# A gated cross-attention block with a routed LoRA layer on eight cores: a new order of the first products, loads and side jobs

## The chip, the cores and the metric

The kernel runs on all 8 cores of one Trainium2 chip, one batch element to a core, with no traffic between cores. The metric is the device time of one execution in microseconds, which is that of the slowest core; lower is better.

## What is computed

```python
x = x + tanh(g_xattn) * cross_attention(layernorm(x), ctx)      # residual inside, too
x = x + tanh(g_ffn)   * lora_layer(layernorm(x))
# cross_attention: rmsnorm with weight, w_q on x, w_k and w_v on ctx,
#   32 heads of 128 on 128 queries and 128 keys, scores + position bias,
#   masked softmax, times values, w_out, plus its own input
# lora_layer: logits = x @ W_router.T ; top 2 of 8 experts, renormalised weights
#   W_base x + b_base + SCALING * sum over experts of weight * B (A x), rank 16
```

All arrays are fp32; a core has 128 tokens of width 512, and 128 context rows.

## The kernel before, in words

The program is written engine by engine, with semaphores set and awaited by hand, so the order of the instructions in each engine's function is the order in which it works.

The 32 heads are taken in 8 groups of 4. Each group needs four weight blocks of 1 MB: KEY, QUERY, VALUE and OUTPUT (`BLOCKS`, lines 33 to 36; the list ends with the last OUTPUT and the BASE weights). They go through a ring of 8 buffers in SBUF, `raw`. SyncE (SP) issues the loads in the order of the list (lines 231 to 245): the context, the first half of KEY 0, x, the second half of KEY 0, the small arrays, the mask, then QUERY 0, VALUE 0 and all others, each as soon as its buffer is free. With each VALUE block goes the position bias of the group (`load_bias`, line 219), which from group 2 on waits until GpSimd has made the masked bias of two groups earlier. With VALUE 1 goes the base bias (`BB_WITH = 1`).

TensorE's order is in lines 671 to 737. It opens with 8 products of zeros (`keep_clock(WARM_UP, ...)`), waits for the context and for the first half of KEY 0, and computes the keys of group 0 from whole fp32 operands (`stationary`, line 566). After three of the four chunks of that it transposes the normalised x (`XS_AT = 3`, lines 575 to 580). Then follow the queries of group 0, the first two chunks of the values (`values(0, (0, 1))`, line 605, whole fp32), the scores of the group (`score_products`, line 634) and the other two chunks of the values. From group 1 on values, outputs and the queries of the groups in `TURNED` use operands split into two fp32r halves, in three passes (`three_passes`, line 590). An fp32 product of the program shows as two records in the profile.

ScalarE makes the upper halves (`upper`, line 314), copies products out of PSUM (`copy`, line 324) and takes the exponentials (line 332). VectorE makes the lower halves (line 417), adds the masked bias to the scores, takes the maxima (`scores`, lines 437 to 446) and normalises (line 455). GpSimd makes the constants and row scalings at the start and the masked bias `bm`, position bias plus mask (`masked_bias`, line 261); `bm` has two buffers, so the one of group g waits until the scores of group g - 2 are taken. In group 1 GpSimd also joins the base bias: it scales `bb` by the gate and adds it to `acc` (lines 294 to 298), which VectorE needs at line 553.

The tail (lines 507 to 558 on VectorE) is a chain: residual sum, layer norm, transposes, LoRA and router product, routing on VectorE (lines 533 to 549), then a transpose of the weighted `hw` on TensorE in the midst of the base products (`HWT_AT`, line 731), its copy by ScalarE, the last two products (line 737) and the output.

Of the kernel before, what the change touches and what calls it, by code (L numbers as in the profile page):

```python
# [9 lines left out]
ALU = mybir.AluOpType  # L10
# [15 lines left out]
EPS = 1e-5  # L26
SCALING = 32 / R
MASKED = 1e30
WARM_UP = 8


KEY, QUERY, VALUE, OUTPUT, BASE = range(5)
# [9 lines left out]
QUARTERED = 3  # L42
# [24 lines left out]
def flamingo_block(nc, x, ctx_t, mask, small, bias, w_k, w_q, w_v, w_o, w_base, w_lora, w_up, b_base, out):  # L67
    weights = {KEY: w_k, QUERY: w_q, VALUE: w_v, OUTPUT: w_o}
    stack = ExitStack()
    with stack:  # L70
# [3 lines left out]
        def sem(name):  # L74
# [90 lines left out]
        x1t_ok, x1t_hi_ok, x1t_lo_ok = sem("x1t_ok"), sem("x1t_hi_ok"), sem("x1t_lo_ok")  # L165
        lora_ps, route, ratio_ok, hw_ok, hwt_ps, hwt_ok, y_ps, y_ok = [
            sem(n) for n in ("lora_ps", "route", "ratio_ok", "hw_ok", "hwt_ps", "hwt_ok", "y_ps", "y_ok")]
        bg_ok, acc_b_ok, x1b_ok, stored = sem("bg_ok"), sem("acc_b_ok"), sem("x1b_ok"), sem("stored")

        lnw, gate = small_sb[:, 0:DC], small_sb[:, DC:DC + 2]  # L170
        HWT_AT = 3
        XS_AT = 3
        BB_WITH = 1
        ROUTE_GAP = 2

        def cols(k):
# [24 lines left out]
        @block.sync  # L201
        def _(sp):
            def load(n):
                kind, g = BLOCKS[n]
                before = n - RAW_RING
                if before >= 0:
                    if before == AT[VALUE, 0]:

                        sp.wait_ge(block_used, before + 1)
                    elif before in SPLIT:  # L210

                        sp.wait_ge(lower_ok, split_count(before, PIECES[before] - 1))
                    else:

                        sp.wait_ge(block_used, before + 1)
                whole = w_base if kind == BASE else weights[kind][g]
                sp.dma_start(raw[:, n % RAW_RING, :, :], whole.rearrange("p (c n) -> p c n", n=W)).then_inc(raw_in[n % RAW_RING], 16)

            def load_bias(g):
                if g >= 2:  # L220

                    sp.wait_ge(bm_ok, g - 1)
                sp.dma_start(bias_sb[:, g % 2, :, :], bias[g, :, :, :]).then_inc(bias_in[g % 2], 16)

            def load_first_keys(half, done):

                own = slice(half * DC // 2, half * DC // 2 + DC // 2)
                src = w_k[0][:, W * own.start:W * own.stop].rearrange("p (c n) -> p c n", n=W)
                sp.dma_start(raw[:, 0, own, :], src).then_inc(done, 16)

            sp.dma_start(ctx_raw[:, :, :], ctx_t).then_inc(ctx_in, 16)
            load_first_keys(0, first_half_in)
            sp.dma_start(x_sb[:, :], x).then_inc(x_in, 16)
            load_first_keys(1, raw_in[0])
            sp.dma_start(small_sb[:, :], small).then_inc(small_in, 16)
            sp.dma_start(mask8[:, :], mask).then_inc(mask_in, 16)
            for n in range(1, len(BLOCKS)):
                load(n)
                kind, g = BLOCKS[n]
                if kind == VALUE:  # L240
                    load_bias(g)
                    if g == BB_WITH:
                        sp.dma_start(bb[:, :], b_base).then_inc(bb_in, 16)
            sp.dma_start(lora_w[:, :, :].rearrange("p c n -> p (c n)"), w_lora).then_inc(lora_in, 16)
            sp.dma_start(up_w[:, :], w_up).then_inc(up_in, 16)

            sp.wait_ge(y_ok, 1)
            sp.dma_start(out[:, HALVES[0]], y_sb[:, HALVES[0]]).then_inc(stored, 16)
            sp.wait_ge(stored, 16 * len(HALVES))

        @block.gpsimd
        def _(pool):
            steps = [0]

            def link(op, wait=True):
                op.then_inc(pool_step, 1)
                steps[0] += 1
                if wait:
                    pool.wait_ge(pool_step, steps[0])

            def masked_bias(g):
                pool.wait_ge(bias_in[g % 2], 16 * (g // 2) + 16)
                if g >= 2:

                    pool.wait_ge(scored, g - 1)
                spread = mneg[:, :].unsqueeze(1).to_broadcast([P, GH, P])
                pool.tensor_tensor(bm[:, g % 2, :, :], bias_sb[:, g % 2, :, :], spread, ALU.add).then_inc(bm_ok, 1)  # L267

            link(pool.memset(ident[:, :], 0.0))
            pool.affine_select(out=ident[:, :], in_=ident[:, :], compare_op=ALU.not_equal, fill=1.0,  # L270
                               base=0, pattern=[[-1, P]], channel_multiplier=1).then_inc(ident_ok, 1)
            for e in range(E):
                pool.memset(expert[:, e:e + 1], float(e)).then_inc(consts_ok, 1)
            link(pool.memset(half_pow[:, :], -0.5))


            pool.wait_ge(mv_ok, 1)
            mean, var = mv[:, 0:1], mv[:, 1:2]
            link(pool.tensor_scalar(scales[:, 0:1], var, EPS, 0.0, ALU.add, ALU.add), wait=False)
            link(pool.tensor_scalar(scales[:, 1:2], var, 1.0 + EPS, EPS * EPS, ALU.mult, ALU.add))  # L280
            pool.tensor_tensor(scales[:, :], scales[:, :], half_pow[:, :], ALU.pow).then_inc(scales_ok, 1)
            pool.wait_ge(scales_ok, 1)
            pool.wait_ge(tanh_ok, 1)
            link(pool.tensor_tensor(gated[:, 0:1], scales[:, 0:1], tg[:, 0:1], ALU.mult))
            link(pool.tensor_tensor(gated[:, 1:2], mean, gated[:, 0:1], ALU.mult))
            link(pool.tensor_scalar(gated[:, 1:2], gated[:, 1:2], -1.0, 0.0, ALU.mult, ALU.add))
            pool.tensor_scalar(gated[:, 0:1], gated[:, 0:1], 1.0, 0.0, ALU.add, ALU.add).then_inc(gated_ok, 1)
            pool.wait_ge(mask_in, 16)
            link(pool.tensor_scalar(mneg[:, :], mask8[:, :], -1.0, MASKED, ALU.add, ALU.mult))
            for g in range(G):  # L290
                masked_bias(g)
                if g == BB_WITH:

                    pool.wait_ge(bb_in, 16)
                    pool.wait_ge(acc_ok, 1)
                    pool.tensor_scalar(bb[:, :], bb[:, :], tg[:, 1:2], 0.0, ALU.mult, ALU.add).then_inc(bg_ok, 1)
                    pool.wait_ge(bg_ok, 1)
                    pool.tensor_tensor(acc_b[:, :], acc[:, :], bb[:, :], ALU.add).then_inc(acc_b_ok, 1)

            pool.wait_ge(square_ok, 1)  # L300
            link(pool.tensor_scalar(rstd1[:, :], square[:, :], 1.0 / D, EPS, ALU.mult, ALU.add))
            pool.tensor_tensor(rstd1[:, :], rstd1[:, :], half_pow[:, 0:1], ALU.pow).then_inc(rstd1_ok, 1)
            pool.wait_ge(rstd1_ok, 1)
            pool.tensor_tensor(tgr[:, :], tg[:, 1:2], rstd1[:, :], ALU.mult).then_inc(tgr_ok, 1)

        @block.scalar
        def _(act):
# [46 lines left out]
            act.wait_ge(gated_ok, 1)  # L354
            act.activation(acc[:, :], x_sb[:, :], ACT.Identity, bias=gated[:, 1:2], scale=gated[:, 0:1]).then_inc(acc_ok, 1)
            copy_projection(kt_sb, ps_k, KEY, 0, kt_ok)
            copy_projection(qt_sb, ps_q, QUERY, 0, qt_ok)
            upper_block(AT[VALUE, 0])
            softmax_exp(0, 0)
            copy_projection(v_sb, ps_v, VALUE, 0, v_ok)  # L360
            for g in range(1, LAST):
# [52 lines left out]
        def _(ve):  # L414
# [64 lines left out]
            for g in range(1, LAST):  # L479
# [5 lines left out]
                attention_lower(g - 1, 0)  # L485
                lower(AT[OUTPUT, g - 1])
                scores(g, 0)
                normalise(g, 0)
                if g + 1 in TURNED:
                    lower(AT[QUERY, g + 1])  # L490
# [48 lines left out]

            ve.wait_ge(consts_ok, E)  # L540
            link(ve.tensor_scalar(first[:, :], expert[:, :], top_f[:, 0:1], None, ALU.is_equal), wait=False)
            link(ve.tensor_scalar(second[:, :], expert[:, :], top_f[:, 1:2], None, ALU.is_equal), wait=False)
            ve.wait_ge(ratio_ok, 1)
            link(ve.tensor_scalar(share[:, :], ratio[:, :], 1.0, 1.0 / SCALING, ALU.add, ALU.mult))
            link(ve.scalar_tensor_tensor(comb[:, :], second[:, :], ratio[:, 0:1], first[:, :], ALU.mult, ALU.add), wait=False)
            link(ve.reciprocal(share[:, :], share[:, :]))
            spread = comb[:, :].unsqueeze(2).to_broadcast([P, E, R])
            ve.scalar_tensor_tensor(hw[:, :].rearrange("p (e r) -> p e r", e=E), ps_lora[:, 0:ER].rearrange("p (e r) -> p e r", e=E),
                                    share[:, 0:1], spread, ALU.mult, ALU.mult).then_inc(hw_ok, 1)
# [11 lines left out]
        def _(pe):  # L561
# [4 lines left out]
            def stationary(kind, g):  # L566
# [3 lines left out]
                for c in range(DC):  # L570
                    if n == 0 and c == 0:
                        pe.wait_ge(first_half_in, 16)
                    if c == (DC // 2 if n == 0 else 0):
                        wait_loaded(pe, n)
                    if n == 0 and c == XS_AT:

                        pe.wait_ge(ident_ok, 1)
                        pe.wait_ge(xs_ok, 1)
                        for k in range(2):
                            transposes(ps_xt[k], xs, xt_ps, PAIRS[k])  # L580
                    if (kind, g) == (QUERY, 0):
                        pe.wait_ge(xt_ok[c // 2], c % 2 + 1)
                    for h in range(GH):
# [85 lines left out]
                    mm.then_inc(block_used, 1)  # L669

            pe.wait_ge(zeros_ok, 1)
            keep_clock(WARM_UP, ps_o, zeros)
            pe.wait_ge(ctx_in, 16)
            stationary(KEY, 0)
            stationary(QUERY, 0)
            values(0, (0, 1))
            score_products(0)
            pe.wait_ge(ctx_lo_ok, 1)
            values(0, (2, 3))
# [117 lines left out]
```

## Time and profile before

| What | us |
|---|---|
| Time, median of 3 runs | 162.47 (161.86 to 162.59) |
| The profiled execution's own time | 162.56 |
| Its span on the slowest core, core 6 | 161.0 |
| Spans of all cores | 142.2 to 161.0 |
| TensorE busy on core 6 | 152.3 |
| VectorE, ScalarE, GpSimd busy on core 6 | 90.4, 83.5, 17.7 |
| HBM read in the span | 38.05 MB |

A span runs from a core's first instruction to its last; the execution's own time is a little longer. The page is that of the slowest core. The granted clock is the share of TensorE's full speed that the chip let it have.

### The profile page before, as it was taken

Reading aid. Unit: us, or ns where it says so; the run is one execution under the profiler, and the core shown is the slowest. Engines: PE = TensorE matmul, PEld = TensorE weight load, DVE = VectorE, ACT = ScalarE, POOL = GpSimd, SP = SyncE. Lnnn points to the kernel's source line nnn. Section 1 sums busy time; section 2 is a strip of 40 time slices with the busy share of each in tenths; the row PEclk is TensorE's granted clock in tenths of the full one; section 3 lists DMA queues with packets and bytes.
Section 4 is the critical chain, followed back from the end, with each engine's and each line's share of the span. In section 5 each row is a group of like instructions: output and inputs, shape, how many; then the busy total and the mean of one; then the engine's idle time right before and its main releaser. Section 6 shows DMA issues by size and latency. Waiting matters only on the chain.

```text
span 161.0 us, 2599 instructions; the slowest of 8 cores (142.2 to 161.0 us)
## 1 busy us (share of the span) xinstructions
PE 152.3 (95%) x857; PEld 138.3 (86%) x857; DVE 90.4 (56%) x125; ACT 83.5 (52%) x163; POOL 17.7 (11%) x36
## 2 busy tenths in 40 slices
PE   6279999999999999999999999999999999999993
PEld 6279979998999889988989898989998999887891
DVE  0022353269484956394857496568358506779672
ACT  0401435752974494458556665748563544886310
POOL 2023300800400300030030040000300000000100
PEclk9956988888888888888888888888888888888888
DMA  4999999999999999999999992999398000000001
GB/s 103 179 397 343 322 340 327 361 350 330 332 342 342 350 354 317 334 348 305 325 325 330 322 320 94 291 295 354 118 315 308 16 0 2 0 0 0 4 0 65
DMA packets 7357, 38.48 MB, mean 239 GB/s; under 512 B 1072, under 2 KB 1328, under 8 KB 3248
## 3 DMA queue, kind: packets, MB, share of 16 engines
q1 hardware_dynamic: 7200, 38.18, 72.2%
q8 instruction: 7, 0.11, 0.3%
q10 hardware_dynamic: 144, 0.13, 0.2%
q14 instruction: 6, 0.05, 0.1%
HBM read 38.05 MB, written 0.26 MB: 238 GB/s over the span
## 4 chain that ended last, share of the span: by engine, by line
PE 91%; DMA 5%; DVE 1%; issue 1%; SPq 0%; DVEq 0%
PE bank L590 40%; PE bank L584 30%; PE bank L645 5%; PE bank L634 5%; PE bank L622 5%; DMA raw<-in_w_k 5%; PE bank L664 1%; PE bank L605 1%; PE bank L721 1%; PE bank L667 1%; DVE y_sb L558 1%; PE bank L737 0%; DVE x L509 0%; PE bank L564 0%; DVE x1c L513 0%
## 5 line engine op out<-in xcount | busy, mean ns | idle before, releaser
L417 DVE TENSOR_TENSOR split<-raw,split 128x1024 fp32r<-128x1024 f32 (+1 forms) x42 | 52.1, 1275 | 22.8 <-ACT split L314 22.7
L314 ACT ACTIVATE split<-raw 128x1024 fp32r<-128x1024 f32 (+1 forms) x44 | 43.3, 1027 | 0.0
L584 PEld LDWEIGHTS bank<-ctx_raw,raw 128*128 128x128 f32 x256 | 37.4, 233 | 4.8 <-issue 4.2
L584 PE MATMUL bank<-ctx_raw,raw 128*128 128x128 f32 x256 | 37.6, 318 | 4.0 <-DMA raw<-in_w_k 4.0
L590 PE MATMUL bank<-split,ctx_hl 128*128 128x512 f32 x90 | 27.4, 448 | 0.0
L590 PE MATMUL bank<-split,at_hl 128*128 128x512 f32 x84 | 23.8, 435 | 0.0
L590 PEld LDWEIGHTS bank<-split,at_hl 128*128 128x128 f32 x84 | 18.2, 218 | 3.5
L267 POOL TENSOR_TENSOR bm<-bias_sb,mneg 128x512 f32<-128x512 f32 x8 | 11.5, 1439 | 87.0 <-DMA bias_sb<-in_bias 87.0
L590 PEld LDWEIGHTS bank<-split,ctx_hl 128*128 128x128 f32 x90 | 18.5, 220 | 2.8
L590 PE MATMUL bank<-split,x_hl 128*128 128x512 f32 x60 | 17.1, 441 | 0.0
L332 ACT ACTIVATE p_sb<-p_sb,nmax 128x128 f32<-128x128 f32 x32 | 12.5, 391 | 7.5 <-DVE nmax L445 7.3
L590 PEld LDWEIGHTS bank<-split,x_hl 128*128 128x128 f32 x60 | 12.7, 219 | 2.2
L324 ACT ACTIVATE kt_sb<-bank 128x512 f32<-128x512 f32 x8 | 4.8, 594 | 15.5 <-PE bank L584 15.5
L584 PE MATMUL bank<-xt,raw 128*128 128x128 f32 x96 | 12.6, 297 | 0.0
L584 PEld LDWEIGHTS bank<-xt,raw 128*128 128x128 f32 x96 | 12.4, 213 | 0.0
L324 ACT ACTIVATE v_sb<-bank 128x512 f32<-128x512 f32 x8 | 4.7, 592 | 12.1 <-PE bank L590 12.1
L634 PEld LDWEIGHTS bank<-kt_sb,qt_sb 128*128 128x128 f32 x64 | 9.8, 222 | 1.1 <-issue 0.6
L645 PEld LDWEIGHTS bank<-pt_sb,v_sb 128*128 128x128 f32 x64 | 9.7, 222 | 1.1 <-issue 0.7
L645 PE MATMUL bank<-pt_sb,v_sb 128*128 128x128 f32 x64 | 10.2, 309 | 0.2 <-ACT pt_sb L324 0.2
L634 PE MATMUL bank<-kt_sb,qt_sb 128*128 128x128 f32 x64 | 9.9, 307 | 0.0
L452 DVE RECIPROCAL rinv<-sums 128x4 f32<-128x4 f32 (+1 forms) x9 | 1.6, 174 | 12.9 <-ACT p_sb L332 12.9
L484 DVE COPY qt_sb<-bank 128x512 f32<-128x512 f32 x5 | 3.5, 691 | 8.6 <-PE bank L622 8.6
(94 smaller groups left out, 122.1 us busy)
## 6 DMA issues: line engine op xcount, KB each, us to landing
raw<-in_w_q SPq DMA_DIRECT2D x8, 1024.0 KB, 15.4
raw<-in_w_v SPq DMA_DIRECT2D x8, 1024.0 KB, 16.2
raw<-in_w_o SPq DMA_DIRECT2D x8, 1024.0 KB, 14.0
raw<-in_w_k SPq DMA_DIRECT2D x7, 1024.0 KB, 14.3
bias_sb<-in_bias SPq DMA_DIRECT2D x8, 256.0 KB, 16.5
raw<-in_w_k SPq DMA_DIRECT2D x2, 512.0 KB, 8.2
raw<-in_w_base SPq DMA_DIRECT2D x1, 1024.0 KB, 9.8
lora_w<-in_w_lora SPq DMA_DIRECT2D x1, 272.0 KB, 10.1
```

The costliest lines, as they stand in the source:

```text
L267: pool.tensor_tensor(bm[:, g % 2, :, :], bias_sb[:, g % 2, :, :], spread, ALU.add).then_inc(bm_ok, 1)
L314: act.activation(part_of(n, piece, 0), raw_of(n, piece), ACT.Copy).then_inc(base_upper_ok if n == AT[BASE, 0] else upper_ok, 1)
L324: act.activation(dst, src, ACT.Copy).then_inc(done, 1)
L332: last = act.activation(p_sb[:, cols(k)], p_sb[:, cols(k)], ACT.Exp, bias=nmax[:, k:k + 1], accum_out=sums[:, k:k + 1])
L417: ve.tensor_tensor(part_of(n, piece, 1), raw_of(n, piece), part_of(n, piece, 0).bitcast(F32), ALU.subtract).then_inc(lower_ok, 1)
L484: ve.tensor_copy(qt_sb[:, :], ps_qt[:, :]).then_inc(qt_turned, 1)
L558: ve.scalar_tensor_tensor(y_sb[:, own], ps_y[n][:, own], tgr[:, 0:1], x1b[:, own], ALU.mult, ALU.add).then_inc(y_ok, 1)
L584: mm = pe.matmul(dst[:, cols(h)], raw[:, n % RAW_RING, c, cols(h)], tokens[:, c, :], start=c == 0 and h == 0, stop=c == DC - 1 and h == GH ...
L590: mm = pe.matmul(dst, left[a], right[b], start=first and n == 0, stop=last and n == 2, skip_group_check=True)
L622: last = pe.transpose(dst[:, cols(k)], src[:, cols(k)], ident[:, :])
L634: last = pe.matmul(ps_s_of[n][:, cols(h)], qt_sb[:, cols(h)], kt_sb[:, cols(h)], start=True, stop=True)
L645: last = pe.matmul(ps_at_of[n][:, cols(h)], v_sb[:, cols(h)], pt_sb[:, cols(h)], start=True, stop=True)
```

## The change

TensorE's products of zeros at the start are left out. Its first products come in a new order: all of KEY 0, the transposes of x, the first half of VALUE 0, then QUERY 0 and the scores. The loads follow: both halves of KEY 0 ahead of x, VALUE 0 ahead of QUERY 0. The position bias of group 0 is loaded behind QUERY 0, that of group 1 behind VALUE 1 and the others behind KEY. GpSimd makes the masked bias of group g once VectorE has the maxima of group g - 1. ScalarE splits the upper pieces of VALUE 0 ahead of its copy of the queries. VectorE joins the base bias in one instruction in group 4, between maxima and normalising, and its load moves behind KEY 4. In the routing on VectorE, `second` is multiplied by the ratio in the same instruction that makes it, and the steps stand in another order.

```diff
-WARM_UP = 8
...
-        XS_AT = 3
-        BB_WITH = 1
+        BB_WITH = 4
...
             load_first_keys(0, first_half_in)
+            load_first_keys(1, raw_in[0])
             sp.dma_start(x_sb[:, :], x).then_inc(x_in, 16)
-            load_first_keys(1, raw_in[0])
             sp.dma_start(small_sb[:, :], small).then_inc(small_in, 16)
             sp.dma_start(mask8[:, :], mask).then_inc(mask_in, 16)
-            for n in range(1, len(BLOCKS)):
+
+            for n in (AT[VALUE, 0], AT[QUERY, 0], *range(QUARTERED, len(BLOCKS))):
                 load(n)
                 kind, g = BLOCKS[n]
-                if kind == VALUE:
+                if kind == (QUERY if g == 0 else VALUE if g == 1 else KEY):
                     load_bias(g)
                     if g == BB_WITH:
                         sp.dma_start(bb[:, :], b_base).then_inc(bb_in, 16)
...
             def masked_bias(g):
                 pool.wait_ge(bias_in[g % 2], 16 * (g // 2) + 16)
-                if g >= 2:
-
-                    pool.wait_ge(scored, g - 1)
+                if g >= 1:
+
+                    pool.wait_ge(nmax_ok, g)
...
             for g in range(G):
                 masked_bias(g)
-                if g == BB_WITH:
-
-                    pool.wait_ge(bb_in, 16)
-                    pool.wait_ge(acc_ok, 1)
-                    pool.tensor_scalar(bb[:, :], bb[:, :], tg[:, 1:2], 0.0, ALU.mult, ALU.add).then_inc(bg_ok, 1)
-                    pool.wait_ge(bg_ok, 1)
-                    pool.tensor_tensor(acc_b[:, :], acc[:, :], bb[:, :], ALU.add).then_inc(acc_b_ok, 1)
...
             copy_projection(kt_sb, ps_k, KEY, 0, kt_ok)
+            upper_block(AT[VALUE, 0])
             copy_projection(qt_sb, ps_q, QUERY, 0, qt_ok)
-            upper_block(AT[VALUE, 0])
             softmax_exp(0, 0)
...
                 scores(g, 0)
+                if g == BB_WITH:
+
+                    ve.wait_ge(bb_in, 16)
+                    ve.wait_ge(acc_ok, 1)
+                    ve.scalar_tensor_tensor(acc_b[:, :], bb[:, :], tg[:, 1:2], acc[:, :], ALU.mult, ALU.add).then_inc(acc_b_ok, 1)
                 normalise(g, 0)
...
             link(ve.tensor_scalar(first[:, :], expert[:, :], top_f[:, 0:1], None, ALU.is_equal), wait=False)
-            link(ve.tensor_scalar(second[:, :], expert[:, :], top_f[:, 1:2], None, ALU.is_equal), wait=False)
             ve.wait_ge(ratio_ok, 1)
-            link(ve.tensor_scalar(share[:, :], ratio[:, :], 1.0, 1.0 / SCALING, ALU.add, ALU.mult))
-            link(ve.scalar_tensor_tensor(comb[:, :], second[:, :], ratio[:, 0:1], first[:, :], ALU.mult, ALU.add), wait=False)
-            link(ve.reciprocal(share[:, :], share[:, :]))
+            link(ve.tensor_scalar(share[:, :], ratio[:, :], 1.0, 1.0 / SCALING, ALU.add, ALU.mult), wait=False)
+            link(ve.tensor_scalar(second[:, :], expert[:, :], top_f[:, 1:2], ratio[:, 0:1], ALU.is_equal, ALU.mult))
+            link(ve.reciprocal(share[:, :], share[:, :]), wait=False)
+            link(ve.tensor_tensor(comb[:, :], second[:, :], first[:, :], ALU.add))
...
                         wait_loaded(pe, n)
-                    if n == 0 and c == XS_AT:
-
-                        pe.wait_ge(ident_ok, 1)
-                        pe.wait_ge(xs_ok, 1)
-                        for k in range(2):
-                            transposes(ps_xt[k], xs, xt_ps, PAIRS[k])
...
             pe.wait_ge(zeros_ok, 1)
-            keep_clock(WARM_UP, ps_o, zeros)
             pe.wait_ge(ctx_in, 16)
             stationary(KEY, 0)
+
+            pe.wait_ge(ident_ok, 1)
+            pe.wait_ge(xs_ok, 1)
+            for n in range(2):
+                transposes(ps_xt[n], xs, xt_ps, PAIRS[n])
+            values(0, (0, 1))
             stationary(QUERY, 0)
-            values(0, (0, 1))
             score_products(0)
```

## Rows read from the trace of the kernel before

**Rows 1.** Spans of the cores, with the mean granted TensorE clock.

```profile
core 0: 143.4 us, clock 1.000
...
core 2: 158.8 us, clock 0.826
...
core 6: 161.0 us, clock 0.815
```

**Rows 2.** The chain that ended last on core 6: start, length, what.

```profile
1.50 7.49 DMA raw<-in_w_k
...
9.13 5.46 PE bank L584 x24
...
148.91 0.54 PE bank L667 x2
```

**Rows 3.** Stretches of core 6: PE busy (instructions), granted clock, DMA share, GB/s.

```profile
8.50:9.00 0.50, 0.00 (x0) 0.50 0.94 385
...
14.50:15.00 0.50, 0.50 (x4) 0.50 1.04 315
15.50:16.00 0.50, 0.50 (x7) 1.00 1.29 393
...
20.50:21.00 0.50, 0.50 (x2) 0.81 0.73 246
```

**Rows 4.** First key products of core 0, then of core 2, in their timelines.

```profile
6.82 2.02 PE L584 MATMUL bank<-ctx_raw,raw 128*128 128x128 f32 x16 [1.58 <-DMA raw<-in_w_k]
...
8.56 4.54 PE L584 MATMUL bank<-ctx_raw,raw 128*128 128x128 f32 x24 [3.34 <-DMA raw<-in_w_k]
```

**Rows 5.** Start of core 6's timeline: start, length, engine, line, what.

```profile
1.47 3.71 PE L564 MATMUL bank<-zeros 128*128 128x128 f32 x16 [1.47 <-DVE zeros L458]
...
9.80 0.69 DVE L460 BATCH_NORM_STATS2 stats<-x_sb 128x6 f32<-128x512 f32 x1 [8.47 <-DMA x_sb<-in_x]
...
12.43 0.57 DVE L464 TENSOR_SCALAR xs<-x_sb,mv,scales 128x512 f32<-128x512 f32 x1 [1.66 <-POOL scales L281]
...
16.14 3.74 PE L584 MATMUL bank<-xt,raw 128*128 128x128 f32 x32
...
19.71 2.16 PE L605 MATMUL bank<-raw,ctx_raw 128*128 128x512 f32 x4
...
19.97 0.60 ACT L324 ACTIVATE qt_sb<-bank 128x512 f32<-128x512 f32 x1 [1.93 <-PE bank L584]
```

**Rows 6.** Core 6: two loads when issued, and their time to landing (last column).

```profile
2.44 0.43 SPq L229 DMA_DIRECT2D raw<-in_w_k  x1
...
raw<-in_w_k SPq DMA_DIRECT2D x1, 512.0 KB, 8.9
...
5.17 0.74 SPq L217 DMA_DIRECT2D raw<-in_w_v  x1
...
raw<-in_w_v SPq DMA_DIRECT2D x1, 1024.0 KB, 12.3
```

**Rows 7.** The tail of core 6's timeline, from routing to the last products.

```profile
154.98 0.15 DVE L544 TENSOR_SCALAR share<-ratio 128x1 f32<-128x1 f32 x1
155.24 0.23 DVE L545 SCALAR_TENSOR_TENSOR comb<-second,ratio,first 128x8 f32<-128x8 f32 x1
...
155.66 0.35 DVE L548 SCALAR_TENSOR_TENSOR hw<-bank,share,comb 128x128 f32<-128x128 f32 x1
...
156.59 0.28 ACT L324 ACTIVATE hwt<-bank 128x128 f32<-128x128 f32 x1 [2.10 <-PE bank L731]
...
157.01 1.31 PE L737 MATMUL bank<-up_w,hwt 128*128 128x256 f32 x4
```

**Rows 8.** Waits of core 6 in sum, then the masked bias of group 1.

```profile
POOL bm L267 <- DMA bias_sb<-in_bias: 87.0, 8, 16.5
...
DVE rinv L452 <- ACT p_sb L332: 12.9, 7, 1.8
...
28.58 1.27 POOL L267 TENSOR_TENSOR bm<-bias_sb,mneg 128x512 f32<-128x512 f32 x1 [8.73 <-DMA bias_sb<-in_bias]
```

More of the change, by code:

```diff
@@ L167, in flamingo_block @@
             sem(n) for n in ("lora_ps", "route", "ratio_ok", "hw_ok", "hwt_ps", "hwt_ok", "y_ps", "y_ok")]
-        bg_ok, acc_b_ok, x1b_ok, stored = sem("bg_ok"), sem("acc_b_ok"), sem("x1b_ok"), sem("stored")
+        acc_b_ok, x1b_ok, stored = sem("acc_b_ok"), sem("x1b_ok"), sem("stored")
         lnw, gate = small_sb[:, 0:DC], small_sb[:, DC:DC + 2]
         HWT_AT = 3
-        XS_AT = 3
-        BB_WITH = 1
+        BB_WITH = 4
         ROUTE_GAP = 2
```

## The prediction

> **What bounds the kernel now.** I began with the spans of the eight cores, since the time is that of the slowest. Core 0 ran at a mean granted clock of 1.000 and needed 143.4 us, core 6 at 0.815 and needed 161.0 us [rows 1]. So only the slow cores count, and all that follows is read on core 6.
>
> Next comes the chain of waits in order of time. It waits 7.49 us for the first half of the first key weights, starts TensorE's real work at 9.13 us, and from there one TensorE piece follows another, with hardly a gap, up to the last output product at 149.45 us (148.91 + 0.54) [rows 2], of which a piece at each end is shown. Two things follow. What VectorE, ScalarE, GpSimd and the queues do in the middle is hidden, as long as nothing grows enough to stop TensorE. And an idle stretch put into TensorE's stream is paid in full, because no later wait is there to swallow it.
>
> Then the granted clock by stretches of core 6 [rows 3]. It is 0.50 (1.2 GHz) at 8.5 us, still 0.50 at 14.5 us, 1.00 (2.4 GHz) at 15.5 us, and 0.81 of full speed from 20.5 us on. TensorE had multiplied zeros from 1.47 us for 3.71 us [rows 5], then sat idle, and the clock had fallen again before the key product began at 9.13 us. On core 6 the warm-up products have thus bought nothing.
>
> **The change part by part.** The sum is made against the profiled execution, 162.56 us with a span of 161.0 us on core 6; that stands 0.1 us above the median of 162.47 us, close enough to be used for it.
>
> *The warm-up.* Off the path on core 6: it ends before 5.2 us, the wait for weights goes on to 9.0 us, and its clock was gone by then. Cost 0 there. Where it did help is seen on core 0, whose weights came early: 16 key records in 2.02 us [rows 4], 126 ns each, where core 6 needs 5.46 us for 24 [rows 2], 228 ns each. Core 2, at 8.56 us, did 24 in 4.54 us [rows 4]. Ends for the slowest core: nothing, as on core 6, and 0.9 us (5.46 - 4.54, as if a core like core 2 fell to core 6's pace). I take 0, as that is the row of the core that decides.
> The Trainium skill (TensorE: Matmul & The Clock Gate, "Part 1: The HAM clock gate") has a rule against this edit: the throttled state is the default, and only activity lifts it, so products without earlier activity run at the low level. Core 0 agrees. By the rule alone, cores such as core 2 would lose up to that 0.9 us and still end no later than core 6 now does; by the row of core 6 the slowest core loses nothing.
>
> *x behind the second half of the keys.* On core 6 that half was issued at 2.44 us and landed 8.9 us later, at 11.3 us [rows 6]. In the queue's order x now ends where this half ended, so x lands at 11.3 us in place of just before 9.80 us, when its statistics began; from there to the end of the scaled x (12.43 + 0.57) was 3.20 us [rows 5], so it is ready at about 14.6 us. The x transposes now follow the whole key product. Its 32 records last until some 15.7 us: 24 at the low clock to 14.6 us (9.13 + 5.46), and eight more, nearly all at the high one, at 126 ns. So x has 1 us of slack on core 6. On a core that did all 32 at 126 ns this cover would be gone, and TensorE would wait 1.4 us for x (from 13.2 us), but no such core is the slowest.
>
> *Values ahead of queries.* The first value weights now land where the query weights did, and those were there when TensorE went on to them, without a wait, at 16.14 us [rows 5]. The query weights land where the values did, at 5.17 + 12.3 = 17.5 us [rows 6]. TensorE wants the values after the transposes, at about 16.2 us, and the queries after four value records, which took 2.16 us mostly at 0.81 [rows 5] and so 1.75 us at full clock (2.16 x 0.81), at about 17.9 us. Both are there; the cover of the queries is 0.4 us.
>
> *What these value products covered.* Before, they stood between the query product and the scores. The scores need the queries copied out of PSUM by ScalarE. The copy ran from 19.97 us for 0.60 us while TensorE, from 19.71 us, ran the values [rows 5]; nobody waited. Now the scores stand right behind the query product, and behind them on TensorE's queue the rest of the values, the next keys and all else. The first product that depends on a copy is seen in the tail: the copy of `hwt` ends at 156.59 + 0.28 = 156.87 us and its product starts at 157.01 us, 0.14 us later [rows 7]. So the scores would start at 19.97 + 0.60 + 0.14 = 20.71 us where TensorE could have gone on at 19.71 us: **1.00 us of new stall, once**. Ends: 0.74 us (copy and start alone, if the product's modelled end overlaps less) and 1.2 us (if the first weight load, 0.2 us, isn't hidden either). I take 1.0, the sum of rows. ScalarE's split of two value pieces now ahead of this copy is done while TensorE multiplies the queries.
>
> *Masked bias behind the maxima, bias loads beside other blocks.* In all eight groups what came last for GpSimd was the bias transfer, 87.0 us of idle together [rows 8], and the scores wanted it later still. From group 2 on the loads leave one or two blocks earlier, behind KEY, and the maxima of the group before lie a whole group ahead of the use. Cost 0, hidden by TensorE's next group. On the SP queue, the load of bias 2 now waits for the first masked bias, with QUERY 2 and all later loads behind it; that is at about 20 us (bias 0 stands behind the megabyte that lands at 17.5 us, and the sum takes 1.27 us). But KEY 1 to KEY 2 are out by then, and bias 1, in the middle of these, landed only at 28.6 us [rows 8], so the transfers have work past the wait. Cost 0. The base bias load leaves the early queue: OUTPUT 0 comes sooner, and nothing waited for it.
>
> *VectorE joins the base bias.* One 128x512 instruction, where the scaled x, a 128x512 one, took 0.57 us [rows 5], between maxima and normalising of group 4, where VectorE waits for the exponentials, 12.9 us over seven groups or 1.84 us each [rows 8]. Cost 0. Even twice 0.57 us fits; without that cover it would be 0.57 to 1.1 us for VectorE, and for TensorE only if the normalised scores came late. GpSimd's two instructions go: off the path.
>
> *Routing order.* This is on the path: `hw` ends at 155.66 + 0.35 = 156.01 us, the copy of its transpose starts at 156.59 us [rows 7], and product and output follow. Before, VectorE's five steps from `first` on had their waits behind `share` and the reciprocal: `comb` starts 0.11 us after `share` ends (154.98 + 0.15) and lasts 0.23 us [rows 7]. Afterwards the first wait stands behind `second`, an eight-column instruction and so as long as `comb`, 0.08 us longer than `share`, and the second behind `comb` in place of the reciprocal of one column. So +0.08 us, or twice that, +0.16 us. From below, a gain of one short step, 0.15 us as `share`'s, isn't excluded. I take +0.1.
>
> Sum: 162.56 + 0 + 1.0 + 0.1 = 163.66, said as **163.6 us**.
>
> **The rivals.** *A: the low-clock stretch is shorter on the slowest core.* Everything above holds, but with no products of zeros ahead, no core has a stretch as long as core 6's. If the worst does the first 24 records in core 2's 4.54 us, 0.9 us come back: 162.7 us. For it: only core 6 was this bad. Against: the slowest of eight counts, and nothing in the change starts the key product earlier.
>
> *B, the other sign: the fall to 0.81 comes later.* Its place is TensorE's clock from 20 us on; its price is 0.19 us of gain for each us of delay. It outweighs the 1.1 us and the bound for faster from a delay of 10 us on; 15 us would give 163.6 - 2.85 = 160.8 us. For it: core 0 never fell [rows 1], so the fall is no law. Against: it comes some 11 us after the start of the real products, which doesn't move. If it went by the start of the zeros, it would move by 7.7 us (9.13 - 1.47), and the time would be 162.1 us, no change.
> The Trainium skill (same page, same part, on the peak-current limiter) says that products of zeros don't trip this limit, and that it takes a whole die. The second is not what this case shows: core 0 kept 1.000 and core 2 of the same die, with a mean of 0.826, did not [rows 1]. By the first, leaving out the zeros moves nothing.
>
> *C: slower still.* The query weights land late, now that TensorE meets them with 0.4 us to spare; 1.1 us late adds 0.7 us: 164.3 us. For it: the cover is thin. Against: the same bytes stand ahead of that place as before.
>
> **How the numbers follow.** Forecast 0.54, A 0.22, B beyond its 10 us 0.10, B with 7.7 us 0.04, C 0.10. A measurement of this kernel can tell about 0.5% from no change, that is 161.66 to 163.28 us. The forecast's own range is 163.0 to 164.1 (the ends of the stall and of the routing), of which 0.08 of chance falls inside the half per cent. Same: 0.22 + 0.04 + 0.08 = 0.34; slower: 0.46 + 0.10 = 0.56; faster 0.10. The range reaches from B's mild case to C: 162.2 to 164.4.
>
> **What would show it.** In the changed profile: no TensorE work before 8.5 to 9.1 us; the key product still beginning there, at 0.50; x transposes behind 32 key records without a wait on the slowest core; about 1.0 us of idle TensorE ahead of the first scores, released by ScalarE's copy of the queries; no other new wait; a tail from the last output product that is 0.1 us longer. I am wrong if the score product follows the queries without that gap, if the key product begins over 1 us earlier, or if the fall to 0.81 moves.

## The result and the profile after

The changed kernel takes 146.8 us (median of four executions, 146.37 to 162.91) where the kernel before took 162.31 us (four, 161.86 to 162.59): a ratio of 0.9035, with an interval of 0.8994 to 0.9077. I had forecast 163.6 us. This ratio can't be read without one more fact: the kernel before was profiled with six cores at mean granted TensorE clocks of 0.815 to 0.836, and its four timed executions took as long, while the executions of the changed kernel that the interval takes had no such core (its 162.91 us had a pair), and timed again later the kernel before itself has medians of 146.36 to 147.33 us. What the change does is therefore read below from comparisons at one clock, where no difference between the two kernels shows: 1.0008 [0.9989, 1.0027] and 1.0018 [0.9993, 1.0043].

The profiled execution of the changed kernel took 146.37 us with a span of 144.7 us on core 7. First the spans of its cores with the mean granted clock, where [rows 1] had 143.4 us on core 0 and 161.0 us on core 6:

```profile
core 0: 144.2 us, clock 1.000
...
core 6: 143.7 us, clock 0.996
core 7: 144.7 us, clock 1.000
```

Core 0 was at 1.000 in both profiles, and it is 0.8 us longer; the changed kernel's own cores differ by as much as that (143.7 to 144.7 us). All of the gain stands on cores that were at 0.815 to 0.836 before. The same is seen in two stretches of core 7: TensorE busy (instructions), granted clock, DMA share, GB/s. In [rows 3] the last of them was at 0.81.

```profile
15.50:16.00 0.50, 0.50 (x7) 1.00 0.90 291
20.50:21.00 0.50, 0.50 (x7) 1.00 1.05 295
```

The chain that ended last on core 7, to the second value product (start, length, what), answers to [rows 2]:

```profile
1.51 7.56 DMA raw<-in_w_k
...
9.20 6.73 PE bank L575 x32
15.93 0.44 PE bank L613 x4
16.37 1.72 PE bank L596 x4
18.09 3.58 PE bank L575 x32
...
21.76 0.61 ACT qt_sb L316
22.36 0.14 issue
22.50 1.13 PE bank L625 x8
...
33.50 1.40 PE bank L581 x6
```

The order is as the prediction had it: 32 key records, transposes of x (L613), half the values (L596), queries, and then a stop. ScalarE's copy of the queries (0.61 us), its start and 0.14 us of issue part the query product from the scores: 22.50 - 21.67 = 0.83 us between the modelled end of the one and the start of the other. TensorE's timeline of core 7, and then of core 0, shows the same in square brackets (idle time before, and what ended it), on each of the eight cores 0.84 us:

```profile
17.93 3.73 PE L575 MATMUL bank<-xt,raw 128*128 128x128 f32 x32
22.50 1.13 PE L625 MATMUL bank<-kt_sb,qt_sb 128*128 128x128 f32 x8 [0.84 <-ACT qt_sb L316]
...
33.26 1.64 PE L581 MATMUL bank<-split,ctx_hl 128*128 128x512 f32 x6
```

```profile
17.16 3.81 PE L575 MATMUL bank<-xt,raw 128*128 128x128 f32 x32 [1.03 <-DMA raw<-in_w_q]
21.81 1.13 PE L625 MATMUL bank<-kt_sb,qt_sb 128*128 128x128 f32 x8 [0.84 <-ACT qt_sb L316]
```

Core 0 also waits 1.03 us for the query weights, so the cover of these is gone there; cores 2 and 4 wait 0.48 and 0.38 us, and core 7, which ends last, not at all.

The tail, from the routing to the copy of `hw`'s transpose, answers to [rows 7]:

```profile
138.65 0.23 DVE L538 TENSOR_SCALAR first<-expert,top_f 128x8 f32<-128x8 f32 x1 [0.17 <-DVE top_f L535]
138.79 0.15 DVE L540 TENSOR_SCALAR share<-ratio 128x1 f32<-128x1 f32 x1
138.85 0.28 DVE L541 TENSOR_SCALAR second<-expert,top_f,ratio 128x8 f32<-128x8 f32 x1
139.24 0.16 DVE L542 RECIPROCAL share<-share 128x1 f32<-128x1 f32 x1
139.32 0.15 DVE L543 TENSOR_TENSOR comb<-second,first 128x8 f32<-128x8 f32 x1
139.58 0.35 DVE L545 SCALAR_TENSOR_TENSOR hw<-bank,share,comb 128x128 f32<-128x128 f32 x1
```

From `first` to `hw` it is 139.58 - 138.65 = 0.93 us; before it was 0.95 us (154.71 to 155.66, `first` on core 6 and `hw` in [rows 7]). `second` grew to 0.28 us with its product, but `comb` as a plain sum takes 0.15 us instead of 0.23.

Last, from the page, the group of the masked bias: busy and mean ns, then idle before and what ended most of it.

```profile
L266 POOL TENSOR_TENSOR bm<-bias_sb,mneg 128x512 f32<-128x512 f32 x8 | 10.8, 1348 | 87.2 <-DVE nmax L437 74.1
```

It now waits for the maxima (74.1 of the 87.2 us), where all eight waited for transfers before [rows 8], and its idle time is as long as it was.

### The profile page after: what moved, and what is told of

Its sections match the earlier page's. It is cut to its first block, busy times and chain, and to the rows that moved or that the text cites. A ratio compares the mean times of both kernels' runs of the same rounds, so it can differ in the third digit from the quotient of the medians.

```text
span 144.7 us, 2566 instructions; the slowest of 8 cores (143.7 to 144.7 us)
## 1 busy us (share of the span) xinstructions
PE 130.9 (90%) x841; PEld 116.5 (81%) x841; DVE 88.8 (61%) x126; ACT 83.1 (57%) x163; POOL 15.0 (10%) x34
## 4 chain that ended last, share of the span: by engine, by line
PE 89%; DMA 5%; DVE 1%; issue 1%; ACT 1%; SPq 0%; DVEq 0%; ACTq 0%
PE bank L581 39%; PE bank L575 29%; DMA raw<-in_w_k 5%; PE bank L613 5%; PE bank L625 5%; PE bank L636 5%; PE bank L655 1%; PE bank L596 1%; PE bank L716 1%; PE bank L658 1%; DVE y_sb L555 1%; DVE x L506 1%; PE bank L732 0%; ACT qt_sb L316 0%; PE bank L561 0%
## 5 line engine op out<-in xcount | busy, mean ns | idle before, releaser
L409 DVE TENSOR_TENSOR split<-raw,split 128x1024 fp32r<-128x1024 f32 (+1 forms) x42 | 48.9, 1202 | 10.6 <-ACT split L306 10.3
L575 PE MATMUL bank<-ctx_raw,raw 128*128 128x128 f32 x256 | 32.9, 291 | 9.2 <-DMA raw<-in_w_k 9.2
L575 PEld LDWEIGHTS bank<-ctx_raw,raw 128*128 128x128 f32 x256 | 32.6, 207 | 9.7 <-issue 9.2
L581 PE MATMUL bank<-split,ctx_hl 128*128 128x512 f32 x90 | 24.4, 407 | 0.0
L581 PE MATMUL bank<-split,at_hl 128*128 128x512 f32 x84 | 20.9, 393 | 0.0
L266 POOL TENSOR_TENSOR bm<-bias_sb,mneg 128x512 f32<-128x512 f32 x8 | 10.8, 1348 | 87.2 <-DVE nmax L437 74.1
L581 PEld LDWEIGHTS bank<-split,at_hl 128*128 128x128 f32 x84 | 15.6, 188 | 3.4
L581 PEld LDWEIGHTS bank<-split,ctx_hl 128*128 128x128 f32 x90 | 15.9, 189 | 2.8
L581 PE MATMUL bank<-split,x_hl 128*128 128x512 f32 x60 | 15.2, 403 | 0.0
L581 PEld LDWEIGHTS bank<-split,x_hl 128*128 128x128 f32 x60 | 10.9, 188 | 2.3
L434 DVE TENSOR_TENSOR p_sb<-bank,bm 128x512 f32<-128x512 f32 (+1 forms) x9 | 5.6, 624 | 3.0 <-PE bank L625 3.0
```

Of the source, the lines that this page charges most:

```text
L409: ve.tensor_tensor(part_of(n, piece, 1), raw_of(n, piece), part_of(n, piece, 0).bitcast(F32), ALU.subtract).then_inc(lower_ok, 1)
L434: ve.tensor_tensor(p_sb[:, own], ps_s_of[n][:, own], bm[:, g % 2, heads, :].rearrange("p h k -> p (h k)"), ALU.add).then_inc(scored, 1)
L575: mm = pe.matmul(dst[:, cols(h)], raw[:, n % RAW_RING, c, cols(h)], tokens[:, c, :], start=c == 0 and h == 0, stop=c == DC - 1 and h == GH ...
L581: mm = pe.matmul(dst, left[a], right[b], start=first and n == 0, stop=last and n == 2, skip_group_check=True)
```

## The experiments

Two accounts stood against each other. One: something in the change (the missing zeros, the stop in TensorE's stream, the moved loads) keeps the granted clock up. The other: the change is worth nothing, and the 0.90 is the clock alone. All kernels were timed against the kernel before on the same chip.

**One part alone, either way.** Four kernels on one chip. `e1_no_warm` is the kernel before without the products of zeros:

```diff
-            keep_clock(WARM_UP, ps_o, zeros)
```

> The kernel before, without its products of zeros; nothing else is changed. Theory W (the zeros bring on the fall to 0.81): no fall, about 145 to 147 us on all cores. Theory S (the new start order, with its pause of TensorE ahead of the first scores, keeps the fall away): the fall stays, 162 to 163 us. Theory J (the side jobs of GpSimd and VectorE bring it on): the fall stays, 162 to 163 us. My prediction put nothing on this edit: 162.5 us.

`e2_after_warm` is the changed kernel with these products put back:

```diff
             pe.wait_ge(zeros_ok, 1)
+            keep_clock(8, ps_o, zeros)
             pe.wait_ge(ctx_in, 16)
```

> The changed kernel with the 8 products of zeros put back. Theory W: the fall to 0.81 comes back, 162 to 164 us. Theories S and J: no fall, 146 to 147 us.

`e3_start_order` is the kernel before with the new order of the first loads and products alone:

```diff
+            load_first_keys(1, raw_in[0])
             sp.dma_start(x_sb[:, :], x).then_inc(x_in, 16)
-            load_first_keys(1, raw_in[0])
...
-            for n in range(1, len(BLOCKS)):
+            for n in (AT[VALUE, 0], AT[QUERY, 0], *range(QUARTERED, len(BLOCKS))):
...
-            stationary(QUERY, 0)
+            pe.wait_ge(ident_ok, 1)
+            pe.wait_ge(xs_ok, 1)
+            for n in range(2):
+                transposes(ps_xt[n], xs, xt_ps, PAIRS[n])
             values(0, (0, 1))
+            stationary(QUERY, 0)
             score_products(0)
```

> The kernel before with the new start order alone (loads, ScalarE's order and TensorE's order of group 0), zeros kept, side jobs of GpSimd and VectorE as before. Theory S: no fall, 146 to 147 us. Theories W and J: the fall stays, and the new stall is added, 163 to 164 us.

`e4_side_jobs` has the other parts alone: bias loads, masked bias behind the maxima, VectorE's base bias, the routing order.

```diff
-                if kind == VALUE:
+                if kind == (VALUE if g <= 1 else KEY):
...
-                if g >= 2:
+                if g >= 1:
-                    pool.wait_ge(scored, g - 1)
+                    pool.wait_ge(nmax_ok, g)
```

> The kernel before with the side jobs alone (VectorE joins the base bias, masked bias behind the maxima, bias loads behind KEY from group 2 on, routing order); zeros and start order as before. Theory J: no fall, 145 to 146 us. Theories W and S: the fall stays, 162 to 163 us.

Measured: `e1_no_warm` 0.9993 [0.9939, 1.0047], `e2_after_warm` 1.0016 [0.9976, 1.0055], `e3_start_order` 1.0063 [1.0025, 1.0101], `e4_side_jobs` 0.9991 [0.9950, 1.0033]. No part has a tenth in it, and the kernel before itself has a median of 146.90 us there: the tenth had gone without any edit. The zeros are worth nothing in either kernel, to within about half a per cent. The new start order alone is 0.3 to 1.0% slower by its interval; on its slowest core TensorE waits for the query weights, and then comes the stop for the copy.

```profile
18.27 3.81 PE L579 MATMUL bank<-xt,raw 128*128 128x128 f32 x32 [1.26 <-DMA raw<-in_w_q]
22.92 1.13 PE L629 MATMUL bank<-kt_sb,qt_sb 128*128 128x128 f32 x8 [0.84 <-ACT qt_sb L325]
```

**The two kernels at one clock.** `e5_after_again` is the changed kernel, `e6_before_again` the kernel before, neither edited, and `e11_after_third` the changed kernel on a third occasion.

> The changed kernel again, as it is, against the kernel before on the same chip. Theory L (the 0.90 came from the fall of the clock to 0.81 in the shown executions of before, which comes to either kernel and not from the change): undisturbed executions within 0.5% of each other, both near 146.8 us, and executions with fallen pairs of cores, 160 to 165 us, of both kernels. Theory K (the change itself keeps the fall away): the changed kernel has none of these, the kernel before has them in about a third of its executions.

> The kernel before again, as it is, to have its profile without the fall. Theory L: 146 to 147 us where no core falls; between the queries and the first scores TensorE has no gap, and the time is as the changed kernel's because TensorE waits some 0.3 to 1.5 us for VectorE's lower half of VALUE 1, as it did in the runs with one part of the change. If the new stall of 0.96 us were paid in full, the changed kernel would be 1 us slower than this one.

> The changed kernel once more, beside the two others on the same chip: within 0.5% of the kernel before, 146.5 us, with the pause ahead of the first scores (0.84 us idle) on every core and no wait for VALUE 1.

Measured: `e5_after_again` 1.0008 [0.9989, 1.0027], `e11_after_third` 1.0018 [0.9993, 1.0043], and `e6_before_again`, the same kernel against itself, 1.0032 [1.0002, 1.0063]; so a third of a per cent is what this measurement gives for nothing at all. Within that the change neither gains nor loses. The profile of `e6_before_again` (146.85 us) also shows the kernel before as it runs with no core at 0.81. Its spans and clocks, of the shortest core, the longest and the one that decided in [rows 1]:

```profile
core 1: 142.9 us, clock 0.999
...
core 3: 145.3 us, clock 0.973
...
core 6: 143.3 us, clock 0.972
```

The mean below 1.000 on cores 3 and 6 is from the start: in a view of windows core 3 reads 0.50 from 8.0 to 14.5 us, and 1.00 at 20.5 us. The chain that ended last, on core 3:

```profile
10.31 23.83 DMA raw<-in_w_o
...
34.23 1.07 ACT split L314
...
35.39 1.73 DVE split L417
37.12 0.14 issue
37.25 3.00 PE bank L590 x12
```

This is another chain than that of [rows 2]. It runs through the landing of the first output weights at 10.31 + 23.83 = 34.14 us, their split on ScalarE and VectorE, and only from 37.25 us on through TensorE. It does so on seven of the eight cores, and in the prediction's own profile it did so on cores 0 and 1, the two that were not at 0.81: on core 0 the piece is 11.07 us, 21.32 us long. TensorE's timeline of core 3 shows a first wait of the same kind a little earlier:

```profile
30.99 1.06 PE L645 MATMUL bank<-pt_sb,v_sb 128*128 128x128 f32 x8
33.12 1.63 PE L590 MATMUL bank<-split,ctx_hl 128*128 128x512 f32 x6 [1.08 <-DVE split L417]
```

Here TensorE waits 1.08 us for the split of the second value weights, without any stop before the scores. The same wait is on four more cores (0.26 to 1.30 us); cores 1, 4 and 6, which end early (142.9 to 143.5 us), have none. In the changed kernel's core 7 the same product starts at 33.26 us, 0.14 us later, with no wait. A stop of 0.84 us stands there in the place of a wait of 1.08 us.

**The stop alone.** `e7_scores_first` is the kernel before with the first values behind the scores:

```diff
-            values(0, (0, 1))
             score_products(0)
+            values(0, (0, 1))
```

> The kernel before with one edit: the first half of the values of group 0 stands behind the scores, so TensorE pauses about 1 us for the copy of the queries. Zeros, loads and side jobs as before. My prediction's sum (an idle stretch is paid in full): 1.0 us slower than before. Theory L with a later wait that swallows it: the wait for VALUE 1 shrinks by as much, 0 to 0.4 us slower. Theory K, if the pause of TensorE is what keeps the fall away: hardly an execution with fallen cores, where the kernel before has a third.

Measured: 1.0051 [1.0018, 1.0084], against 1.0032 [1.0002, 1.0063] for the unchanged kernel `e6_before_again`, timed beside it: the point estimates differ by 0.2%, some 0.3 us, where the stop is 0.84 us long. Twelve executions of each have means 0.22 us apart (95% interval -0.25 to 0.69), which leaves out a stop paid in full; the interval of 1.0051 alone, up to 1.2 us, doesn't. TensorE of core 0:

```profile
20.01 1.13 PE L634 MATMUL bank<-kt_sb,qt_sb 128*128 128x128 f32 x8 [0.84 <-ACT qt_sb L324]
...
32.48 1.64 PE L590 MATMUL bank<-split,ctx_hl 128*128 128x512 f32 x6
```

The 0.84 us stand before the scores as in the changed kernel, and the wait ahead of the product at 32.48 us, which core 0 of `e6_before_again` has with 1.30 us, is gone on every core.

**No stop at all in the new order.** `e8_half_each` is the changed kernel with the first value weights loaded in halves on either side of the query weights, and one value chunk on either side of the query product, so that something covers the copy again:

```diff
+            load_first_values(0, first_values_in)
-            for n in (AT[VALUE, 0], AT[QUERY, 0], *range(QUARTERED, len(BLOCKS))):
-                load(n)
+            for n in (AT[QUERY, 0], AT[VALUE, 0], *range(QUARTERED, len(BLOCKS))):
+                if n == AT[VALUE, 0]:
+                    load_first_values(1, raw_in[AT[VALUE, 0]])
+                else:
+                    load(n)
...
-            values(0, (0, 1))
+            values(0, (0,))
             stationary(QUERY, 0)
+            values(0, (1,))
             score_products(0)
```

> The changed kernel with the first values loaded in halves around the first queries, and one of the two value chunks behind the query product to cover the copy of the queries. It does the same work. If the stall at the scores (0.84 us idle) and the wait for the query weights (0 to 1 us) are on the path: both nearly go, and up to 1 us comes off, 145.8 us. If the wait for VALUE 1 takes their place (its transfer lands no sooner): TensorE waits there, 0 to 0.3 us off.

Measured: 1.0131 [1.0081, 1.0181], slower. Its slowest core:

```profile
13.85 0.63 PE L622 MATMUL bank<-ident,xs 128*128 128x128 f32 x4 [1.09 <-DVE xs L465]
14.42 1.10 PE L605 MATMUL bank<-raw,ctx_raw 128*128 128x512 f32 x2
17.98 5.44 PE L584 MATMUL bank<-xt,raw 128*128 128x128 f32 x32 [2.47 <-DMA raw<-in_w_q]
23.25 1.02 PE L605 MATMUL bank<-raw,ctx_raw 128*128 128x512 f32 x2
24.26 1.13 PE L634 MATMUL bank<-kt_sb,qt_sb 128*128 128x128 f32 x8
```

The stop is gone, but with only one value chunk ahead TensorE comes to the queries before their weights do, and idles 2.47 us; the query product behind that takes 5.44 us instead of 3.81, with the granted clock at 0.50 from 19.0 to 22.0 us. Seven of the eight cores wait for the query weights, 0.59 to 2.47 us. So this didn't test the stop by itself; it showed that one value chunk ahead of the queries doesn't cover the transfer.

**The transfers taken out of the way.** `e9_bias_later` is the kernel before with bias 1 and the base bias behind the first output weights, so that these can come sooner and the masked bias no longer runs beside the split of the second value weights:

```diff
-                if kind == VALUE:
+                if (kind, g) == (OUTPUT, 0):
+                    load_bias(1)
+                if kind == VALUE and g != 1:
                     load_bias(g)
-                    if g == BB_WITH:
+                if (kind, g) == (OUTPUT, 0):
```

`e10_best_of` does so with the changed kernel's side jobs, the old start order and no zeros.

```diff
-                if kind == VALUE:
+                if (kind, g) == (OUTPUT, 0):
+                    load_bias(1)
+                if g != 1 and kind == (VALUE if g == 0 else KEY):
...
-            keep_clock(WARM_UP, ps_o, zeros)
```

> The kernel before with one edit: the bias of group 1 (and the base bias) is loaded behind OUTPUT 0, not behind VALUE 1, so that GpSimd's masked bias no longer runs beside VectorE's lower half of VALUE 1. Theory: at full clock this half is what TensorE waits for (0.3 to 1.5 us), part of it because VectorE's first piece takes about 1.9 us beside GpSimd and 1.2 us alone. Then the first lower piece takes 1.2 us, the wait shrinks by up to 0.7 us, and the time by 0.3 to 0.7 us. Rival: the wait is all the transfer of VALUE 1, or GpSimd then runs beside the lower half of OUTPUT 0 and costs as much there: no change.

> The old start order (no pause of TensorE for the copy of the queries) without the products of zeros, with the side jobs of the changed kernel, and with the bias of group 1 behind OUTPUT 0. If pause and wait for VALUE 1 are one for the other, and the masked bias is what makes VALUE 1 late: 0.5 to 1 us below both kernels, 145.8 to 146.2 us. If VALUE 1's transfer is the limit: as both, 146.5 us.

Measured: `e9_bias_later` 1.0007 [0.9969, 1.0044], `e10_best_of` 0.9986 [0.9955, 1.0017]. The waits that both aimed at did shrink: for the second value weights TensorE waits up to 1.30 us in `e6_before_again`, up to 0.82 us in `e9_bias_later` and up to 0.71 us in `e10_best_of`. On core 6 of `e9_bias_later` the second value product starts at 31.56 us with no wait, 1.6 us ahead of core 3 above, and still this core is one of the two that end last, at 145.6 us. (Core 6 of `e6_before_again` starts it at 31.70 us with no wait, so the lead isn't the edit's.) The chain of that core shows where the 1.6 us went, then TensorE's timeline the waits, and last VectorE's the split behind the first of them:

```profile
19.38 25.32 DMA raw<-in_w_v
...
45.80 0.58 ACT kt_sb L326
...
47.81 0.50 ACT q_sb L326
```

```profile
36.12 3.00 PE L592 MATMUL bank<-split,at_hl 128*128 128x512 f32 x12 [0.63 <-DVE split L419]
...
43.66 3.04 PE L592 MATMUL bank<-split,x_hl 128*128 128x512 f32 x12 [0.54 <-DVE split L419]
47.11 1.13 PE L647 MATMUL bank<-pt_sb,v_sb 128*128 128x128 f32 x8 [0.41 <-ACT pt_sb L326]
48.44 0.63 PE L624 MATMUL bank<-ident,q_sb 128*128 128x128 f32 x4 [0.20 <-ACT q_sb L326]
```

```profile
34.02 3.08 DVE L419 TENSOR_TENSOR split<-raw,split 128x1024 fp32r<-128x1024 f32 x2 [0.73 <-ACT split L316]
```

TensorE pays 0.63 + 0.54 + 0.41 + 0.20 = 1.78 us in four pieces. The first is for the split of the output weights: the masked bias, moved away from the second value weights, now runs beside this one (33.58 to 34.89 us), and the pair takes 3.08 us instead of 2.36, as the rival in the expectation had it. The second is for a split of query weights. The last two stand behind the next landing, that of the third value weights at 19.38 + 25.32 = 44.70 us, with ScalarE's copies queued behind it. On the slowest core of `e10_best_of` the chain holds the landing of value weights at 43.86 us in the same place. In both runs an earlier TensorE met the next split and the next transfer.

## Why the prediction was wrong

**The base of the sum failed, and it decided the time.** I wrote that "only the slow cores count" and that the execution was "close enough to be used" for the kernel. It was close to that set of executions, but not to the kernel: `e6_before_again`, with not a line changed, ends at 146.85 us. The rows said so: core 0 ran the same program in 143.4 us [rows 1], and what sets two cores of eight apart by 17 us isn't in the program. The fall to 0.81, whose moving I had named as a sign of being wrong, is absent from the profile after. All of 163.6 us but the 1.1 us of the change was taken from a clock that the forecast treated as a property of the kernel. Against its own base at one clock, the sum would have been 146.36 + 1.1 = 147.5 us, a ratio of 1.0075, and that too lies outside 1.0008 [0.9989, 1.0027].

**"Paid in full" failed.** The sentence "no later wait is there to swallow it" was read on core 6, whose TensorE at 0.81 gave the transfers time to come in ahead. At full clock the wait for the second value weights and the landing of the first output weights stand some 11 us behind the stop, and TensorE arrives there early by up to 1.30 us. The stop is in the changed kernel as forecast, with the releaser and the place named; it measures 0.84 us, inside its ends of 0.74 and 1.2, and that wait is gone where it stands (`e6_before_again` against `e7_scores_first`). The whole change shows no such cost, 1.0008 and 1.0018 where 0.84 us would be 1.0057. The start order alone does show one (`e3_start_order`, 1.0063), so what of the rest of the change gives it back is not separated. The later wait was to be seen in the chain of core 0 in the profile that I had, and I read that of core 6 only.

**Rival B** pointed at the clock and gave it 0.10, but as an effect of the change's timing. Its price was off too: I took 0.19 us of gain for each us. In the chains, a group lasts 14.70 us at full clock (50.50 to 65.20, core 7 of the changed kernel) and 16.92 us at 0.81 (42.01 to 58.93, core 6 of the kernel before), so it is 1 - 14.70/16.92 = 0.13 for each us spent at 0.81; seven such groups, 2.22 us each, would make 15.5 of the 15.7 us between 161.0 and 145.3.

**The ends of the range** were added up wrong: the stall and the routing give 162.56 + 0.74 - 0.15 = 163.15 and 162.56 + 1.2 + 0.16 = 163.92 where I wrote 163.0 and 164.1, and rival B's mild case of 162.1 lies below the 162.2 that was to hold it. The miss doesn't hang on this.

**Warm-up, 0:** holds, 0.9993 [0.9939, 1.0047] and 1.0016 [0.9976, 1.0055]. **Rival A** fell: core 7, which ends last, took 6.73 us for its 32 key records, where A's pace would have given 4.54 + 8 x 0.126 = 5.55.

**x, 1 us of slack:** holds on core 7, whose transposes follow the keys without a wait. The 1.4 us foreseen for a core with fast keys came on cores whose keys came early: core 6 of `e5_after_again`, where they began at 6.72 us, waits 1.99 us for x, and core 6 of `e11_after_third` 1.91 us. "No such core is the slowest" held in the first and failed in the second, where that core ends last, at 144.7 us.

**Query weights, 0.4 us of cover:** thin, as said, and in fact missing on three cores (1.03, 0.48 and 0.38 us). **Rival C** is half true: the wait is there, in `e11_after_third` with 1.42 us on the core that ends last, and the kernel is still at 1.0018.

**Masked bias, bias loads and base bias, 0:** hold in sum, `e4_side_jobs` 0.9991 [0.9950, 1.0033]. "Off the path" for GpSimd's join of the base bias was read at 0.81 only: on core 3 of `e6_before_again` its sum (34.74 to 36.02 us) overlaps the first split of the output weights, which takes 1.73 us on the chain above and has a median of 1.22 us on this core. Together with the start order these parts may do more: that order alone has 1.0063 [1.0025, 1.0101], the whole change 1.0008 and 1.0018. The landing of the output weights, ahead of which the base bias no longer stands, doesn't explain it, as it is in no core's chain of the changed kernel and in none of `e3_start_order`, and the intervals of `e3_start_order` and `e11_after_third` overlap; so this is not shown.

**Routing, +0.1 us:** measured -0.02 us. The step that was mis-sized is `comb`, which I gave its old 0.23 us though it lost its product.

What stays open is what makes the clock fall on one occasion and not on another, and whether the change has a part in it. `e6_before_again` and `e9_bias_later` were profiled without it though neither has the stop, so the stop isn't needed for it to stay away. Cores near 0.81 came in 1 of 5, 0 of 12 and 1 of 12 executions of the changed kernel, in 10 of 35, 5 of 29 and 11 of 29 of the kernel before, and yet in 0 of 12 of that kernel as `e6_before_again`; so that the change makes the fall rarer is neither shown nor excluded.

## What to carry to other kernels

Ahead of any sum, ask whether the slowest core runs the same program at another granted clock than its neighbours; if it does, work the sum out for the core at full clock as well, and take the other one as a case of its own. A wait that is added ahead of a later wait costs only what the later one doesn't take back, so follow the chain on a core of each clock to the next landing behind the edit. To make TensorE earlier in a stretch that waits for transfers gained nothing here, as it met the next split and the next transfer.

## What the runs showed of the hardware

VectorE's split and GpSimd hinder each other, and which of them pays differs. With nothing beside it, a pair of 128x1024 splits of the second value weights takes 2.36 us (cores 0, 2 and 3 of the changed kernel). On core 3 of `e6_before_again` it takes 3.06 us, and there the masked bias, a sum of two tiles that began before it, overlaps its first 0.84 us:

```profile
30.61 1.28 POOL L267 TENSOR_TENSOR bm<-bias_sb,mneg 128x512 f32<-128x512 f32 x1 [10.38 <-DMA bias_sb<-in_bias]
```

```profile
31.05 3.06 DVE L417 TENSOR_TENSOR split<-raw,split 128x1024 fp32r<-128x1024 f32 x2 [4.35 <-ACT split L314]
```

The loss, 3.06 - 2.36 = 0.70 us, is most of the overlap (30.61 + 1.28 - 31.05 = 0.84 us). On the other five cores of the changed kernel, overlaps of 0.31 to 1.22 us cost 0.17 to 1.08 us, each time 0.13 to 0.15 us less than the overlap. With the scaling of the base bias, which begins after the split, it is GpSimd that pays. On core 0 of `e7_scores_first` the split keeps its 2.36 us and the scaling takes 2.73 us; on core 6 of the kernel before, with no split beside it, the same scaling took 0.70 us:

```profile
30.05 2.36 DVE L417 TENSOR_TENSOR split<-raw,split 128x1024 fp32r<-128x1024 f32 x2 [4.01 <-ACT split L314]
```

```profile
30.16 2.73 POOL L296 TENSOR_SCALAR bb<-bb,tg 128x512 f32<-128x512 f32 x1
```

```profile
29.84 0.70 POOL L296 TENSOR_SCALAR bb<-bb,tg 128x512 f32<-128x512 f32 x1
```

The Trainium skill (GPSIMD Engine Reference, "1. Specifications") lists the SBUF interface as shared with VectorE, with contention for VectorE instructions that have two SBUF inputs; the split is one, and these traces agree.

The granted clock has to be read beside the pace. On core 7 of the changed kernel, with no TensorE work ahead of the keys, its column shows 1.00 from the start, yet the first 27 key records take 6.10 us, 226 ns each, and the 32 of the query product from 17.93 us on take 3.73 us, 117 ns each. On core 3 of `e6_before_again`, where zeros went ahead, 24 key records take 5.46 us, 228 ns each, and there the column reads 0.50 up to 14.5 us. So 1.00 in this column doesn't always mean the fast pace, and the mean clocks of the two kernels can't be compared to a per cent. A level that shows as full speed as long as the record holds no change of it would explain this; that is argued, not shown.
